# Leaving out the semaphore waits that other waits already imply, in a cross-attention and feed-forward block

### Which function is being tuned?

```python
def _L0_xattn_ref(queries, keys, values, wq, wk, wv, wo):     # 16 heads of 8
    Q = (queries @ wq).reshape(Bv, Lv, H, Dh).transpose(0, 2, 3, 1)
    K = (keys @ wk).reshape(Bv, Lv, H, Dh).transpose(0, 2, 3, 1)
    V = (values @ wv).reshape(Bv, Lv, H, Dh).transpose(0, 2, 3, 1)
    corr = jnp.fft.irfft(jnp.fft.rfft(Q, axis=-1) * jnp.conj(jnp.fft.rfft(K, axis=-1)), n=Lv, axis=-1)
    k_top = int(math.floor(C * math.log(Lv)))                 # 4
    top_vals, top_idx = jax.lax.top_k(corr, k_top)
    w = jax.nn.softmax(top_vals, axis=-1)
    t = jnp.arange(Dh)
    out = jnp.zeros_like(V)
    for i in range(k_top):
        gather_idx = (t[None, None, :] - top_idx[..., i]) % Dh
        out = out + w[..., i, None] * jnp.take_along_axis(V, gather_idx[..., None], axis=2)
    return out.transpose(0, 2, 1, 3).reshape(Bv, Lv, D_MODEL) @ wo

def _L0_ffn_ref(x, w1, conv_w, conv_b, w2):                   # hidden size 512
    h = bit_linear(x, w1)             # rows of x rounded to 8 bits, weights to -1, 0, 1
    h = depthwise_conv1d(h.transpose(0, 2, 1), conv_w, conv_b)
    h = jax.nn.silu(h.transpose(0, 2, 1))
    return bit_linear(h, w2)

x = x + _L0_xattn_ref(_layernorm(x), ctx_1024, ctx_1024, wq, wk, wv, wo)
x = x + _L0_ffn_ref(_layernorm(x), w1, conv_w, conv_b, w2)
```

### What was edited?

Each of the waits taken out is on a count that another wait of the same engine, earlier in its stream or right beside it, already guarantees: for instance, TensorE's `values` waited for s_xcT of its chunk, which `q_and_k` of the same chunk had waited for before it. Two waits move: `hidden_tiles` and `hidden_conv` no longer wait, and `hidden_4`, the first of them, does so for all; the middle tap of the third tile waits for s_hid_conv in place of s_hid5 and s_hid_conv. The instructions that compute, their order and the transfers stay as they are.

```diff
--- before.py
+++ after.py
@@ -266,7 +266,6 @@
 
             def keep(c):
 
-                sp.wait_ge(s_x2, c.number + 1)
                 if c.has(2):
                     sp.wait_ge(s_out, c.number - 1)
                 sp.dma_start(x2_late[:, c.slot], x2[:, c.slot]).then_inc(x2_kept[c.slot], 16)
@@ -317,11 +316,9 @@
                 pool.wait_ge(s_var, c.number + 1)
                 pool.tensor_tensor(rs[:, c.slot], var[:, c.slot], neg_half[:, :], ALU.pow).then_inc(s_rs, 1)
 
-            def norm(c, src, neg_m, rs, s_rs, s_used, xn, s_xn):
+            def norm(c, src, neg_m, rs, s_rs, xn, s_xn):
 
                 pool.wait_ge(s_rs, c.number + 1)
-                if c.has(2):
-                    pool.wait_ge(s_used, c.number - 1)
                 for t in range(NT):
                     last = pool.tensor_scalar(xn[:, c.slot, t], src[:, c.slot, t], neg_m[:, c.slot, t:t + 1],
                                               rs[:, c.slot, t:t + 1], ALU.add, ALU.mult)
@@ -334,7 +331,7 @@
                 root(c, var1, s_var1, rstd1, s_rstd1)
 
             def norm1(c):
-                norm(c, x_in, neg_m1, rstd1, s_rstd1, s_xcT_ps, xn1, s_xn1)
+                norm(c, x_in, neg_m1, rstd1, s_rstd1, xn1, s_xn1)
 
             def variance2(c):
                 variance(c, mv2, s_mv2, var2, s_var2, neg_m2)
@@ -343,13 +340,11 @@
                 root(c, var2, s_var2, rstd2, s_rstd2)
 
             def norm2(c):
-                norm(c, x2, neg_m2, rstd2, s_rstd2, s_xr, xn2, s_xn2)
+                norm(c, x2, neg_m2, rstd2, s_rstd2, xn2, s_xn2)
 
             def prob(c):
 
                 pool.wait_ge(s_inv_total, c.number + 1)
-                if c.has(1):
-                    pool.wait_ge(s_hit, c.number)
                 pool.tensor_tensor(prob_s[:, :, :], grow_s[:, c.slot], inv_total_s[:, c.slot].unsqueeze(2).broadcast_to([128, NB, TOP]),
                                    ALU.mult).then_inc(s_prob, 1)
 
@@ -373,8 +368,6 @@
             def near_heads(c):
 
                 pool.wait_ge(s_roll, c.number + 1)
-                if c.has(2):
-                    pool.wait_ge(s_nearT, c.number - 1)
                 pool.tensor_tensor(near_s[:, c.slot].rearrange("p b (h d) -> p b h d", d=DH),
                                    roll_w[:, :, :].unsqueeze(2).broadcast_to([128, NB, NEAR, DH]),
                                    near.unsqueeze(1).unsqueeze(3).broadcast_to([128, NB, NEAR, DH]),
@@ -383,8 +376,6 @@
             def spread(c):
 
                 pool.wait_ge(s_nearT, c.number + 1)
-                if c.has(2):
-                    pool.wait_ge(s_mixed_ps, c.number - 1)
                 pool.tensor_tensor(mixT[:, c.slot].rearrange("p b (q n) -> p b q n", n=32),
                                    nearT_s[:, c.slot].unsqueeze(2).broadcast_to([128, NB, QUADS, 32]),
                                    quad.unsqueeze(1).unsqueeze(3).broadcast_to([128, NB, QUADS, 32]),
@@ -400,8 +391,6 @@
             def quant_x(c):
 
                 pool.wait_ge(s_xr, c.number + 1)
-                if c.has(2):
-                    pool.wait_ge(s_xqT_ps, c.number - 1)
                 for t in range(NT):
                     last = pool.tensor_scalar(xq[:, c.slot, t], xr[:, c.slot, t], -ROUND, unit1_s[:, c.slot, t:t + 1],
                                               ALU.add, ALU.mult)
@@ -463,22 +452,18 @@
                     last = vec.bn_stats(st[:, c.slot, t], src[:, c.slot, t])
                 last.then_inc(s_st, 1)
 
-            def moments(c, st, s_st, mv, s_mv, s_used):
+            def moments(c, st, s_st, mv, s_mv):
                 dve.wait_ge(s_st, c.number + 1)
-                if c.has(2):
-                    dve.wait_ge(s_used, c.number - 1)
                 for t in range(NT):
                     last = vec.bn_aggr(mv[:, c.slot, t], st[:, c.slot, t])
                 last.then_inc(s_mv, 1)
 
             def stats1(c):
                 dve.wait_ge(x_loaded[c.slot], 16 * c.turn + 16)
-                if c.has(2):
-                    dve.wait_ge(s_mv1, c.number - 1)
                 stats(c, x_in, st1, s_st1)
 
             def moments1(c):
-                moments(c, st1, s_st1, mv1, s_mv1, s_var1)
+                moments(c, st1, s_st1, mv1, s_mv1)
 
             def spectrum(c):
                 dve.wait_ge(s_q_spec, c.number + 1)
@@ -486,47 +471,33 @@
 
             def largest(c):
                 dve.wait_ge(s_corr, c.number + 1)
-                if c.has(2):
-                    dve.wait_ge(s_drop, c.number - 1)
                 for b in range(NB):
                     last = vec.max(top_v[:, c.slot, b], bank2[:, b * L:(b + 1) * L])
                 last.then_inc(s_top_v, 1)
 
             def lags(c):
-                dve.wait_ge(s_top_v, c.number + 1)
-                if c.has(2):
-                    dve.wait_ge(s_shift, c.number - 1)
                 for b in range(NB):
                     last = vec.max_index(top_i[:, c.slot, b], top_v[:, c.slot, b], bank2[:, b * L:(b + 1) * L])
                 last.then_inc(s_top_i, 1)
 
             def drop(c):
                 dve.wait_ge(s_top_v, c.number + 1)
-                if c.has(2):
-                    dve.wait_ge(s_tanh, c.number - 1)
                 vec.tensor_tensor(drop_s[:, c.slot].rearrange("p (b i) -> p b i", b=NB), top_v[:, c.slot, :, 0:TOP],
                                   top_v[:, c.slot, :, 0:1].broadcast_to([128, NB, TOP]), ALU.subtract).then_inc(s_drop, 1)
 
             def shift(c):
-                dve.wait_ge(s_top_i, c.number + 1)
-                if c.has(2):
-                    dve.wait_ge(s_same, c.number - 1)
                 vec.tensor_scalar(shift_s[:, c.slot].rearrange("p (b i) -> p b i", b=NB), top_i[:, c.slot, :, 0:TOP], DH - 1, None,
                                   ALU.bitwise_and).then_inc(s_shift, 1)
 
             def same(c):
 
                 dve.wait_ge(s_shift, c.number + 1)
-                if c.has(2):
-                    dve.wait_ge(s_hit, c.number - 1)
                 vec.tensor_tensor(same_s[:, c.slot], shift_s[:, c.slot].unsqueeze(1).broadcast_to([128, DH, NB * TOP]),
                                   roll.unsqueeze(2).broadcast_to([128, DH, NB * TOP]), ALU.is_equal).then_inc(s_same, 1)
 
 
             def below(c):
                 dve.wait_ge(s_tanh, c.number + 1)
-                if c.has(2):
-                    dve.wait_ge(s_grow, c.number - 1)
                 vec.tensor_scalar(above_s[:, c.slot], half_tanh[:, c.slot], 1.0, None, ALU.add)
                 vec.tensor_scalar(below_s[:, c.slot], half_tanh[:, c.slot], -1.0, 1.0, ALU.mult, ALU.add).then_inc(s_below, 1)
 
@@ -536,8 +507,6 @@
 
             def grow(c):
                 dve.wait_ge(s_inv_below, c.number + 1)
-                if c.has(2):
-                    dve.wait_ge(s_prob, c.number - 1)
                 vec.tensor_tensor(grow_s[:, c.slot].rearrange("p b i -> p (b i)"), above_s[:, c.slot], inv_below_s[:, c.slot],
                                   ALU.mult).then_inc(s_grow, 1)
 
@@ -551,8 +520,6 @@
 
             def turn_near(c):
                 dve.wait_ge(s_near, c.number + 1)
-                if c.has(2):
-                    dve.wait_ge(s_mixT, c.number - 1)
                 vec.transpose(nearT_s[:, c.slot].rearrange("p b n -> p (b n)"),
                               near_s[:, c.slot].rearrange("p b n -> p (b n)")).then_inc(s_nearT, 1)
 
@@ -560,25 +527,20 @@
                 dve.wait_ge(s_attn, c.number + 1)
                 dve.wait_ge(res_loaded[c.slot], 16 * c.turn + 16)
                 if c.has(2):
-                    dve.wait_ge(s_xn2, c.number - 1)
                     dve.wait_ge(x2_kept[c.slot], 16 * c.turn)
                 vec.tensor_tensor(x2[:, c.slot], bank3[:, 0:TOK].rearrange("p (t d) -> p t d", t=NT), x_res[:, c.slot],
                                   ALU.add).then_inc(s_x2, 1)
 
             def stats2(c):
                 dve.wait_ge(s_x2, c.number + 1)
-                if c.has(2):
-                    dve.wait_ge(s_mv2, c.number - 1)
                 stats(c, x2, st2, s_st2)
 
             def moments2(c):
-                moments(c, st2, s_st2, mv2, s_mv2, s_var2)
+                moments(c, st2, s_st2, mv2, s_mv2)
 
 
             def peak1(c):
                 dve.wait_ge(s_xn2, c.number + 1)
-                if c.has(2):
-                    dve.wait_ge(s_unit1, c.number - 1)
                 vec.tensor_reduce(am1[:, c.slot], xn2[:, c.slot], AX.X, ALU.max, apply_absolute_value=True).then_inc(s_am1, 1)
 
             def unit(c, am, s_am, unit_s, s_unit):
@@ -586,8 +548,6 @@
                 vec.tensor_scalar(unit_s[:, c.slot], am[:, c.slot], CLIP, 1.0 / QMAX, ALU.max, ALU.mult).then_inc(s_unit, 1)
 
             def unit1(c):
-                if c.has(2):
-                    dve.wait_ge(s_xq, c.number - 1)
                 unit(c, am1, s_am1, unit1_s, s_unit1)
 
             def scale1(c):
@@ -627,8 +587,6 @@
 
             def peak2(c):
                 dve.wait_ge(s_hT, c.number + 1)
```

(48 more changed lines are left out.)

### What did one profiled run look like?

How to read it: one execution, slowest core, us unless ns; L and a number is a source line. 1 busy time by engine, 2 the same in 40 slices (tenths; PEclk the granted TensorE clock), 3 DMA queues, 4 the chain that set the end, 5 groups by cost and what they waited for, 6 DMA issues and landing times.

```text
span 204.5 us, 4916 instructions
## 1 busy us (share of the span) xinstructions
PE 175.3 (86%) x1420; PEld 148.5 (73%) x1420; DVE 166.9 (82%) x770; ACT 126.6 (62%) x242; POOL 132.2 (65%) x328
## 2 busy tenths in 40 slices
PE   0488877979999999999999999999999996949632
PEld 0357655868989898989898989898989784837421
DVE  1478768789999999999999999999999899673631
ACT  0323342577777777777777777777777758572821
POOL 3125788887788888888887888878884848360000
PEclk9999999999999999999999999999999999985975
DMA  5802210111112121212121212122020210101000
GB/s 147 227 8 77 56 51 26 53 55 53 53 51 80 53 80 51 80 55 77 51 80 55 80 51 79 55 79 79 5 77 3 77 55 0 55 0 51 0 26 26
DMA packets 22187, 11.83 MB, mean 58 GB/s; under 512 B 2449, under 2 KB 22033, under 8 KB 22161
## 3 DMA queue, kind: packets, MB, share of 16 engines
q1 hardware_dynamic: 22160, 11.52, 19.4%
HBM read 7.32 MB, written 2.10 MB: 46 GB/s over the span
## 4 chain that ended last, share of the span: by engine, by line
PE 71%; ACT 8%; DVE 7%; POOL 6%; issue 5%; DMA 1%; DVEq 0%; ACTq 0%; POOLq 0%
PE bank L874 11%; PE bank L900 8%; PE bank L827 8%; PE bank L889 7%; PE bank L809 6%; PE bank L850 6%; PE bank L835 5%; PE bank L908 4%; PE bank L916 4%; ACT hr L746 3%; PE bank L797 3%; PE bank L857 3%; PE bank L819 3%; ACT hqT L752 2%; PE bank L866 2%
## 5 line engine op out<-in xcount | busy, mean ns | idle before, releaser
L711 ACT ACTIVATE y<-bank,conv_bias,taps 128x256 f32<-128x256 f32 x48 | 25.8, 571 | 11.6 <-PE bank L874 10.7
L874 PE MATMUL bank<-xqT,w1T 128*128 128x256 f32 x96 | 26.4, 412 | 0.5 <-ACT xqT L701 0.5
L605 DVE SCALAR_TENSOR_TENSOR y<-bank,taps,y 128x252 f32<-128x252 f32 x48 | 21.4, 473 | 6.4 <-ACT y L711 6.4
L746 ACT ACTIVATE hr<-bank,round_s,scale_s 128x512 f32<-128x512 f32 x32 | 23.1, 779 | 3.1 <-DVE scale_s L641 3.1
L318 POOL TENSOR_TENSOR rstd<-var,neg_half 128x2 f32<-128x2 f32 x32 | 22.7, 710 | 1.7
L889 PE MATMUL bank<-xqT,w1T_tap 128*128 128x256 f32 x96 | 23.6, 382 | 0.0
L632 DVE TENSOR_REDUCE am<-bank 128x2 f32<-128x1024 f32 x16 | 19.4, 1210 | 4.8 <-PE bank L900 4.8
L874 PEld LDWEIGHTS bank<-xqT,w1T 128*128 128x128 f32 x96 | 17.6, 197 | 7.6 <-issue 4.3
L693 ACT COPY q_spec<-bank 128x512 f32<-128x512 f32 x16 | 9.4, 586 | 19.7 <-PE bank L827 19.7
L313 POOL TENSOR_SCALAR var<-mv 128x2 f32<-128x2 f32 x32 | 7.6, 236 | 21.4 <-DVE mv L471 20.1
L612 DVE SCALAR_TENSOR_TENSOR y<-bank,taps,y 128x252 f32<-128x252 f32 x48 | 20.8, 460 | 0.1
(11 more groups left out here) (94 smaller groups left out, 440.9 us busy)
## 6 DMA issues: line engine op xcount, KB each, us to landing
x_in<-in_x SPq DMA_DIRECT2D x16, 128.0 KB, 2.3
ctx_in<-in_ctx SPq DMA_DIRECT2D x16, 128.0 KB, 2.1
x_res<-in_x SPq DMA_DIRECT2D x16, 128.0 KB, 2.1
x_late<-x SPq DMA_DIRECT2D x16, 128.0 KB, 2.1
result<-res SPq DMA_DIRECT2D x16, 128.0 KB, 2.1
w_in<-in_L_ffn_w SPq DMA_DIRECT2D x2, 256.0 KB, 4.1
tab<-in_table SPq DMA_DIRECT2D x1, 232.0 KB, 3.8
wq_s<-in_L_xattn_wq SPq DMA_DIRECT2D x1, 64.0 KB, 3.3
```

Source lines behind the costliest of these rows:

```text
L605: last = vec.scalar_tensor_tensor(y_v[:, :, 1:L], hid[:, :, 0:L - 1], taps[:, j, 0:1], y_v[:, :, 1:L], ALU.mult, ALU.add)
L711: last = sc.activation(y[:, c.slot, j], hid_tile(j), ACT.Identity, bias=conv_bias[:, j:j + 1], scale=taps[:, j, 1:2])
L746: last = sc.activation(hr[:, c.slot, t], bank67[:, t], ACT.Identity, bias=round_s[:, 0:1], scale=scale2_s[:, c.slot, t:t + 1])
L874: last = mm(hid_tile(j), w1T[:, j], xqT[:, c.slot, :, 1:L + 1], start=True, stop=True)
```

### What were the times without the change?

| | before |
|---|---|
| time, median of 3 runs | 208.5 us (207.96 to 208.88) |
| time of the profiled execution | 206.27 us |
| its span | 204.5 us |
| mean granted TensorE clock | 0.964 |
| PE busy, x instructions | 175.3 us (86%), x1420 |
| PEld busy | 148.5 us (73%), x1420 |
| DVE busy | 166.9 us (82%), x770 |
| ACT busy | 126.6 us (62%), x242 |
| POOL busy | 132.2 us (65%), x328 |

### Did it help?

The edit saved 0.58% of the run time.

| | before | after |
|---|---|---|
| time, median of 20 runs each, taken side by side | 208.34 us (206.28 to 209.0) | 206.74 us (205.44 to 207.68) |
| ratio after / before | | 0.9942, 95% interval 0.9915 to 0.997 |
| time of the profiled execution | 206.27 us | 207.36 us |
| its span | 204.5 us | 205.6 us |
| mean granted TensorE clock of that execution | 0.964 | 0.957 |

The kernel became 0.58% faster (interval 0.3% to 0.85%), about 1.2 us. The ratio is estimated from the single runs and is not the quotient of the two medians, 206.74 / 208.34 = 0.992; here and in the experiments the runs of one kernel fall into two kinds, and a median moves with their share. The two profiled executions stand the other way round, 204.5 and 205.6 us, and that has to be cleared up before they can be compared.

What follows compares the result with a forecast made beforehand. TensorE was taken to bound the steady stages; 208.5 us less 0.3 us of VectorE issue time in fill and drain, with nothing from the other sixteen steps, gave 208.2 us, range 206.6 to 209.1 us.

Steps and rivals of the forecast that it cites:

- TensorE bounds the steady part: Steady stages: TensorE busy for the whole 20 us of each stretch, a step taking 10.19 us; nothing gained in sixteen steps.
- a wait that is already met costs nothing visible: Fill, GpSimd: normalising began 0.11 us after its rstd with one wait (chunk 0) and with two (chunk 3).
- forecast of no change: Whole kernel: 208.2 us against 208.5 us, within 0.5%, chance 0.69.
- faster by over 0.5%: Whole kernel: the case of a gain of over 0.5%, chance 0.24.
- its lower end: TensorE's weight loads at L900: if waits cost issue time, at most 1.9 us gained there, giving 206.6 us.
- Idle time of the weight loads is not the waits' doing: TensorE's idle 1.9 us at L900 and 4.3 us at L874 put down to smaller matmul groups ahead; zero gain taken.
- Fill and drain give 0.2 to 0.45 us of VectorE's issue time: VectorE in nine steps of fill and drain: 0.02 to 0.05 us gained in each, 0.2 to 0.45 us in all.
- All are met when their engine reaches them. What they can still cost is issue time: All engines: each of some forty waits removed per step is already met when reached, so only issue time can be gained.

### Why the prediction's range held, and which step of it failed

The forecast was 208.2 us and no change, because TensorE bounds the steady part, because a wait that is already met costs nothing visible, and because all that could be gained was a few hundredths of a microsecond of VectorE's issue time in each step of fill and drain. The time, 206.74 us, lies inside the range of 206.6 to 209.1 us, near its end; the forecast of no change missed a gain that is clear of noise (ratio 0.9942, interval 0.9915 to 0.997), a case (faster by over 0.5%) to which it gave a chance of 0.24. That the range held is luck: its lower end was worked out from 1.9 us of idle time of TensorE's weight loads, which did not change at all, and the gain came from an engine that the forecast did not look at.

**The main cause.** Taking out one wait of ScalarE, the met wait for s_hid_conv ahead of the Silu of `silu_product`, let the table load that is put in before the first Silu start 0.02 us behind the copy ahead of it, while VectorE's convolution ran, instead of after it. The other wait there, for the convolution (s_conv5), had stood in an instruction of its own ahead of the load; left alone, it moved onto the Silu behind the load. Before, ScalarE idled 0.87 us for the convolution and then loaded for 1.28 us while TensorE idled 1.19 us for ScalarE's Silus; after, TensorE idled 0.34 us. With that one wait taken out alone, the stretch from the first corr matmul to a fixed point of the steady part near 101 us took 83.27 us, as with the whole change (83.29 us), against 84.13 us before, and the ratio was 0.993 (0.9893 to 0.9967). With every other wait left out and that one put back it took 84.07 us, ratio 1.000 (0.9957 to 1.0044). With none left out and the two waits only in the other order it took 83.38 us, ratio 0.9948 (0.9912 to 0.9985). With every wait kept and the table loaded at 9.3 us by a Silu over a few numbers it took 83.27 us, ratio 0.9972 (0.993 to 1.0015, so that its time alone shows no gain).

**TensorE bounds the steady part, which does not move: right.** A step took 10.20 us, against 10.19 us before, with some forty waits fewer.

**Idle time of the weight loads is not the waits' doing: right.** It was 1.9 us and 4.3 us before, and 1.9 us and 4.3 us after, ahead of the same two groups, h_T and hidden_4. The forecast took the line of the second for a group with one wait that keeps it; that line serves hidden_5 too, which lost its wait, but the idle time stands ahead of hidden_4, the first of the two.

**Fill and drain give 0.2 to 0.45 us of VectorE's issue time: more than was seen.** With all waits left out but that one of the Silu, the trace is shorter than that of before by 0.06 us between the first corr and 101 us and by 0.08 us between there and 171 us (70.24 against 70.32 us), no more than traces with the load at one place differ (0.1 us). The last 33 us can't be compared in the traces, as the clock differs there; in the timed runs that kernel is within 0.05 us of the kernel before in each kind of run (206.42 and 208.48 against 206.47 and 208.52 us). Medians of 4 and 8 runs are good to some 0.2 us, an estimate, so the lower end of the term isn't excluded.

**"All are met when their engine reaches them. What they can still cost is issue time": the step that failed.** The first sentence holds for s_hid_conv as well. But a met wait decides where an unmet one beside it goes. With two waits ahead of the instruction that needed a table, the one written second stood ahead of the load; with one, it stood on the instruction itself, behind the load. The forecast looked at TensorE's, GpSimd's and VectorE's waits and never at ScalarE's, although the chain of waits of the kernel before has the place. From it (ACTq is ScalarE's sequencer, and L723 is the wait for s_conv5):

```profile
41.58 0.02 ACTq L723
41.60 0.03 issue
41.63 0.08 ACT L726
41.71 0.07 issue
41.78 0.02 ACTq L738
41.80 1.13 issue
42.92 0.47 ACT h L726
```

The 1.13 us of "issue" between the table load's start and the Silu are most of the load of 1.28 us. The next longest such piece between 22 and 100 us is 0.44 us, and that no arithmetic explains the 1.13 us was the reason to ask what ScalarE did in them.

The Trainium skill ("ScalarE: Activation LUTs", section "What ACT_TABLE_LOAD costs") has 1283 ns for a load, and this trace agrees, 1.28 us. It also puts a drain of about 1380 ns beside it, 2.66 us in all for a switch. This case's traces do not show it: the load began 0.02 us behind the end of the copy at 41.56 us and the Silu began at 42.87 us, 1.31 us behind that end. The measurement decides: a switch cost 1.3 us here.

**Where the rest of the timed gain is.** The stretch up to 171 us accounts for 0.88 us; the medians differ by 1.60 us, the ratio by 1.2 us (0.6 to 1.8 us). The runs fall into two kinds by their mean granted clock. These are the medians of each kind, with the number of runs (46 of before, taken beside the experiments):

| | higher clock | lower clock, 0.955 to 0.958 |
|---|---|---|
| before | 206.47 us (22, 0.963 to 0.965) | 208.52 us (24) |
| all redundant waits out, but that one of the Silu | 206.42 us (4, 0.963 to 0.965) | 208.48 us (8) |
| that one wait out alone | 205.55 us (4, 0.972) | 206.84 us (8) |
| the change | 205.53 us (6, 0.972 to 0.973) | 207.08 us (14) |

The change gains 0.94 us in one kind and 1.44 us in the other, the one wait alone 0.92 and 1.68 us, and all the others 0.05 and 0.04 us. Runs of one kind spread over about 1 us, so medians of so few are good to some 0.2 us, an estimate. The part above 0.9 us thus comes with the same wait, in the runs of lower clock.

**What stays open.** Why a start of the drain 0.9 us earlier saves more than 0.9 us in the runs of lower clock was not tried; it goes with when TensorE's clock falls in the drain.

### What carries over to other kernels?

A met wait cost next to nothing here: 489 wait instructions fewer were worth 0.06 us of an 84 us stretch, which is within the difference of single traces. Look instead at which waits stand ahead of the table load of the first Silu or of another function that needs one, since the load (1.28 us here) can be held back by them; give that instruction a single wait, put the late wait first, or run the function once on a few numbers where ScalarE is idle. When two profiles disagree with the timed medians, cut both at the same points of the work and read the granted clock of each part before looking for a cause.

### What did the runs show of the hardware?

- With two waits ahead of the Silu that needed a table, the one written second (s_conv5, and s_hid_conv once their order was turned) was an instruction of its own ahead of the load, and the Silu carried the other; with one wait, the Silu carried it and nothing stood ahead of the load, which then started 0.02 us behind the copy (41.58 us, copy ended at 41.56 us).
- The granted clock falls to one half, 1.2 GHz, in the drain, where TensorE has idle time between its groups (busy 3.01 of 5 us from 170 to 175 us), and it does not fall alike in all runs: the profile of before had 1.00 to 182 us, that of after 0.55 as early as 174 to 176 us, and of 46 runs of the kernel before 22 had a mean of 0.963 to 0.965 and 24 one of 0.955 to 0.957. The kernel before was 2.05 us apart between its two kinds of runs (206.47 and 208.52 us), more than the whole change gives.
- In the fill the same ten weight transposes took 1.17 us (0.40, 0.44, 0.33) in the profile of before and 2.03 us (0.64, 0.85, 0.54) in that of after, at a granted clock that reads 1.00. The kernel with the table loaded early and all waits kept had 0.64, 0.85 and 0.37 us there, so the waits are not the cause; what is stays open.
